# The first batches' preparation in an order of its own, ahead of the attention's regular periods

**Profiler page.** One profiled execution on the slowest core, in us unless ns is written; L12 is line 12 of the kernel. 1 busy time (PEld: TensorE's weight loads), 2 busy tenths in 40 slices (PEclk: granted clock), 3 DMA queues, 4 the chain that ended last, 5 costly groups with the idle time before them and its releaser, 6 DMA issues. The chain is left out here.

```text
span 1012.2 us, 22830 instructions
## 1 busy us (share of the span) xinstructions
PE 932.9 (92%) x7535; PEld 786.6 (78%) x7535; DVE 721.6 (71%) x2185; ACT 518.8 (51%) x1498; POOL 470.4 (46%) x660
## 2 busy tenths in 40 slices
PE   2999999999999999988999999999999974499997
PEld 1888888888888788976888899998898962256664
DVE  2689999999998675875567677777676665555552
ACT  1788888888888677644333344333344314012111
POOL 6576777677765467764022222123321222344432
PEclk9999999999999899998999999999999995599999
DMA  9301000100000112228000012300000007211110
GB/s 257 110 19 36 19 20 19 36 19 19 22 17 3 37 57 73 89 61 254 28 1 1 1 48 79 120 15 5 19 1 1 1 19 293 96 35 36 40 37 7
DMA packets 39540, 51.90 MB, mean 51 GB/s; under 512 B 6027, under 2 KB 35488, under 8 KB 39426
## 3 DMA queue, kind: packets, MB, share of 16 engines
q1 hardware_dynamic: 37410, 45.82, 14.5%
q0 software_dynamic: 2016, 4.64, 1.6%
HBM read 46.74 MB, written 4.62 MB: 51 GB/s over the span
## 5 line engine op out<-in xcount | busy, mean ns | idle before, releaser
L622 ACT ACTIVATE cx<-cT,nmax 112x375 f32<-112x375 f32 x256 | 153.3, 601 | 10.7 <-DVE nmax L814 8.4
L806 DVE CUSTOM_DVE_ANT_0 cT<-ps,maskf 112x375 f32<-112x375 f32 x256 | 128.1, 542 | 10.4 <-PE ps L341 9.6
L2020 POOL TENSOR_TENSOR tr<-hT,wihT 128x448 f32<-128x448 f32 x24 | 28.1, 1171 | 212.9 <-ACT wihT L1716 212.9
L354 PE MATMUL pt<-ident,cx 112*125 112x112 f32 x768 | 122.9, 284 | 3.3 <-DVE eT L822 1.7
L354 PEld LDWEIGHTS pt<-ident,cx 112*125 112x125 f32 x768 | 101.0, 188 | 26.4 <-issue 17.6
L1689 ACT ACTIVATE e<-pc,nb,kr 125x112 f32<-125x112 f32 x144 | 62.0, 441 | 53.2 <-DVE nb L1799 53.2
L2214 PE MATMUL e_ph<-e_up,e_xT 128*128 x168 | 81.0, 607 | 1.7 <-DVE e_xT L2437 1.7
L1559 PEld LDWEIGHTS pc<-qT,cT 128*125 128x125 f32 x576 | 68.3, 189 | 3.2 <-ACT e L1689 1.2
L1570 PE MATMUL pu<-cx,e 125*112 125x257 f32 x288 | 70.4, 382 | 0.0
L932 DVE SCALAR_TENSOR_TENSOR x_ext<-ps,gates,x_ext 112x256 f32<-112x256 f32 x128 | 52.8, 477 | 24.7 <-PE ps L516 24.5
L2312 ACT ACTIVATE e_th<-e_ph 128x512 f32<-128x512 f32 x21 | 12.5, 597 | 112.8 <-PE e_ph L2214 112.8
(11 more groups left out here) (348 smaller groups left out, 2702.1 us busy)
## 6 DMA issues: line engine op xcount, KB each, us to landing
e_up<-in_up_dram SPq DMA_DIRECT2D x8, 1024.0 KB, 13.9
ctxT<-in_ctxT_dram SPq DMA_DIRECT2D x16, 375.0 KB, 3.0
cx<-in_ctx_dram SPq DMA_DIRECT2D x48, 125.0 KB
cT<-in_ctxT_dram SPq DMA_DIRECT2D x16, 375.0 KB
rows<-in_ctx_dram SPq DMA_DIRECT2D x12, 375.0 KB
down<-in_down_dram SPq DMA_DIRECT2D x8, 512.0 KB, 7.5
down<-in_w_dram SPq DMA_DIRECT2D x2, 1024.0 KB, 12.1
x_rows<-x_ext SPq DMA_DIRECT2D x4, 455.0 KB, 3.4
```

The lines of the kernel that those rows point to most:

```text
L354: m = pe.transpose(pt[:KP, j % 2, kt * S:(kt + 1) * S], ex[:, i % RING, kt * KP:(kt + 1) * KP], ident[:S, :S])
L622: act.activation(ex[:, i % RING, :], sm[:, i % RING, :], ACT.Exp, bias=nmax[par][:, i % H:i % H + 1], accum_out=esum[par][:, h:h + 1]).the ...
L806: dve.tensor_tensor_reduce(sm[:, i % RING, :], ps[:S, j, 0:KEYS], maskf[par][:], 1.0, -3.4028234e38, ALU.mult, ALU.max, mx[par][:, i % H:i ...
```

**Timings so far.**

| what | value |
|---|---|
| median of 3 runs | 1012.8 us |
| profiled execution, its own time | 1014.26 us |
| span of that execution | 1012.2 us |
| TensorE busy | 932.9 us (92%) |
| VectorE, ScalarE, GpSimd busy | 721.6, 518.8, 470.4 us |
| TensorE busy from 120 to 280 us | 157.73 of 160 us |
| TensorE busy from 0 to 30 us | 9.4 of 30 us |
| GpSimd's split of context batch 0 | from 15.11 to 17.64 us |
| GpSimd's split of query batch 0 | from 20.70 to 22.63 us |
| all large loads of the start landed by | about 32 us |

**Task.**

```python
def _L0_xattn_ref(q, k, v, mask, Wq, bq, Wk, bk, Wv, bv, Wo, bo):
    qh = jnp.einsum('bsd,hdk->bhsk', q, Wq) + bq[None, :, None, :]
    kh = jnp.einsum('bsd,hdk->bhsk', k, Wk) + bk[None, :, None, :]
    vh = jnp.einsum('bsd,hdk->bhsk', v, Wv) + bv[None, :, None, :]
    scores = jnp.einsum('bhsk,bhtk->bhst', qh, kh) / dk ** 0.5
    scores = jnp.where(mask[:, None, :, :], scores, jnp.float32(-1e-06))
    attn = jax.nn.softmax(scores, axis=-1)
    out = jnp.einsum('bhst,bhtk->bhsk', attn, vh)
    ...
    return out @ Wo + bo

x = x + _L0_xattn_ref(_layernorm(x), ctx_1024, ctx_1024, mask, ...)
x = x + _L0_ffn_ref(_layernorm(x), ...)     # 8 experts, all computed, top 2 gated
x = x + _L1_xattn_ref(_layernorm(x), ctx_1024, ...)   # slots, 3 GRU rounds
x = x + _L1_ffn_ref(_layernorm(x), ...)     # 8 experts, routed
```

**Patch.** GpSimd, VectorE, ScalarE and TensorE each get the steps of the first batches written out ahead of their loops. The statistics and normalisation of batches 0 and 1 and the split of context 0 come before GpSimd's clearing of the two value tiles; VectorE takes the statistics before the weight splits; TensorE transposes batch 0 as soon as the identity is made and forms its queries as soon as the weights land. GpSimd's loop then starts at b = 0. The amount of work is the same.

```diff
--- before.py
+++ after.py
@@ -537,8 +537,10 @@
                                   start=(o == 0), stop=(o == DC - 1))
             m.then_inc(folded, 1)
 
-        pe.wait_ge(made, 11)
+        pe.wait_ge(made, 10)
+        turn_x(0)
         pe.wait_ge(w_in, 16 * NW)
+        queries(0)
         pe.wait_ge(w_lo, 2)
         for b in PERIODS:
             k = 4 * b
@@ -565,7 +567,8 @@
             turn(k + 2, 0)
             score(k + 3)
             turn(k + 2, 1)
-            turn_x(b + 2)
+            if b > -2:
+                turn_x(b + 2)
             keys(b + 1, 0)
             turn(k + 2, 2)
             attend(b, 0)
@@ -578,7 +581,8 @@
             keys(b + 1, 1)
             turn(k + 3, 2)
             turn(k + 3, 3)
-            queries(b + 2)
+            if b > -2:
+                queries(b + 2)
         gated_bias(B - 3)
         logits(B - 2)
         attend(B - 1, 1)
@@ -657,6 +661,8 @@
             if not is_batch(b):
                 return
             act.wait_ge(*pf_done(f"V{n}", b))
+            if b < 2 and n == 0:
+                act.wait_ge(made, 11)
             src, dst = bank(f"V{n}", b), v[b % 2]
             nt = 2 if n == 0 else 1
             to = dst[:, 2 * n:2 * n + nt, :].rearrange("k t (g q d) -> k (t g) q d", q=4, d=DK)[:, :, 0:4:3, :]
@@ -725,6 +731,7 @@
         def second_hi(es):
             act.activation(w2s[0][:, es, :], w2[:, es, :], ACT.Copy).then_inc(w_hi, 1)
 
+        x_up(0)
         act.wait_ge(w_in, 16 * NW)
         for parts, whole in ((wks, wk), (wvs, wv)):
             act.activation(parts[0][:], whole[:], ACT.Copy).then_inc(w_hi, 1)
@@ -751,7 +758,8 @@
             gate_exp(b - 2)
             copy(k + 2, 1)
             exp(k + 2, 3)
-            x_up(b + 2)
+            if b > -2:
+                x_up(b + 2)
             keys_up(b + 1, 0)
             keys_hi(b + 1, 0)
             exp(k + 3, 0)
@@ -992,6 +1000,8 @@
         dve.wait_ge(shifted, 3)
         dve.tensor_copy(shiftq[:], shift[:, 0:1].to_broadcast([P, S])).then_inc(made, 1)
         dve.wait_ge(x_in, 16)
+        stats(0)
+        stats(1)
         for n, (parts, whole) in enumerate(((wks, wk), (wvs, wv))):
             dve.wait_ge(w_hi, n + 1)
             dve.tensor_tensor(parts[1][:], whole[:], parts[0][:].bitcast(F32), ALU.subtract).then_inc(w_lo, 1)
@@ -1032,7 +1042,8 @@
             mask_max(k + 3, 3)
             copy(k + 2, 2)
             negate(k + 3, 2)
-            stats(b + 3)
+            if b > -2:
+                stats(b + 3)
             copy(k + 2, 3)
             gates_up(b - 2)
             mask_max(k + 4, 0)
@@ -1276,11 +1287,23 @@
         for part in (*ctxs[0], *ctxs[1]):
             pool.memset(part[:, :, KEYS:KW].bitcast(F32), 0.0)
         pool.memset(onesk[:], 1.0)
+        root(0)
+        normalise(0)
+        split(0)
+        root(1)
+        normalise(1)
         pool.wait_ge(made, 10)
         for par in range(2):
             m = pool.memset(v[par][:], 0.0)
         m.then_inc(made, 1)
-        for b in PERIODS:
+        part_queries(0)
+        split_queries(0)
+        keys_lo(0, 0)
+        convert(0)
+        centroid_roots()
+        root(2)
+        split(1)
+        for b in range(B):
             keys_lo(b, 1)
             norms(b - 2)
             part_queries(b + 1)
@@ -1289,8 +1312,6 @@
                 bias(b)
             normalise(b + 2)
             split_queries(b + 1)
-            if b == -1:
-                centroid_roots()
             convert(b + 1)
             root2(b - 1)
             normalise2(b - 1)
```

**After the run.** New time over old: 0.9951, so close to no change.

| | before | after |
|---|---|---|
| median of 7 runs each | 1012.84 us | 1008.41 us |
| ratio of the two, 95% interval | | 0.9951 (0.9936 to 0.9967) |
| span of the profiled execution | 1012.2 us | 1007.1 us |
| first score matmul | 25.74 us | 20.35 us |
| last score matmul of the attention | 337.5 us | 332.2 us |

What follows compares the result with a forecast made beforehand. With TensorE almost always busy once attention runs, GpSimd's early list sets the first score and so the start: 25.74 to near 20.1 us, 5.6 us earlier. 1012.8 - 5.6 = 1007.2 us, range 1004.9 to 1010.0.

Steps and rivals of the forecast that it cites:

- the first scores decide: Start of the attention: TensorE is almost always busy afterwards, so the first scores count; from 25.74 to near 20.1 us.
- the rest of the kernel shifts with them: After the first scores: TensorE's load is unchanged, so the 5.6 us shift should reach the end.
- GpSimd's list: GpSimd's early steps, context 0's split to the keys' low part: from about 8.0 to about 20 us, setting the first score.
- the root of batch 1: GpSimd's early work, between the split of context 0 and normalising batch 1: about 0.9 us.
- the old delay: Kernel before: batch 0's rows normalised only at 12.63 us, as VectorE took statistics after weight splits awaiting weights at 8.39 us.
- The way to the other side: Periods 0 and 1: loads or context 1 splits asked for too early, TensorE waits, about 1013.5 us; within 0.3%: 0.10.
- the rest of x: Early loads: the next context and the remaining x land before they are asked for; everything large has landed by 32 us.

**Why the prediction was right, and what its reason left out.**

**What bounds the start.** The prediction said that the first scores decide, and that the rest of the kernel shifts with them. That held. The first score came at 20.35 us instead of 25.74, the last score of the attention at 332.2 instead of 337.5, and the span fell by 5.1 us. With 2.7 us of clearing added to GpSimd's early work the first score came 2.9 us later and the last one 2.4 us later, and the ratio to the kernel before rose from 0.9951 to 0.9975. In nine traces with first scores from 19.10 to 25.74 us the attention took 311.3 to 312.1 us from first to last score.

**The main cause.** GpSimd's list of early work sets the first score, and it starts at 4.2 us instead of 11.6 us, because VectorE takes the statistics of the first batches before the weights land. The first score came 5.4 us earlier and not 7.4. From its start to the masking of the queries the list now takes 11.5 instead of 6.3 us, as it contains the clearing of the values (2.7 us), the rows of batch 1 (1.2 us) and a wait for the context's mask (1.1 us); from the masking to the first score it takes 4.6 instead of 7.9 us. With the statistics alone put back behind the weight splits (and ScalarE's copy that hangs on them), the changed kernel's first score fell back from 20.35 to 25.36 us: GpSimd stood idle for 7.7 us. The early statistics are needed for the gain, but they are not all of it, as told below.

**GpSimd's list.** The prediction added up GpSimd's steps from the split of context 0 to the low part of the keys, from 8.0 us to about 20, with the first score at 20.1. In the trace the same list runs from 7.64 to 20.20 us, with the first score at 20.35. One term was too small: the root of batch 1 took 1.6 us, from 10.15 to 11.76, instead of 0.9, as its two steps took 0.67 and 0.86 us beside VectorE's weight splits. The context landed 0.4 us earlier than assumed and gave part of that back.

**What the reason left out.** The prediction gave one reason for the old delay, that VectorE came to the statistics late. That is needed but does not suffice. With the early statistics put into the kernel before and nothing else, the profiled execution had its first score at 25.29 us, because two things that the prediction did not name took their place: TensorE waited for the weights' low parts before it turned batch 0, and VectorE made these low parts beside GpSimd's context split in 3.7 us instead of 1.3. Other executions of that kernel gained about 3 us at the same clock (spans of 1008.4 to 1009.4 us against 1012.05), still little more than half of the whole. Either of two other parts of the change brings most of the rest. With TensorE's early transposition and queries added the first score came at 21.25 us. With GpSimd's new order added instead, TensorE and ScalarE as before, it came at 20.49 us, as GpSimd then clears the values while the queries are made. With both it is 20.35 us, so beside GpSimd's new order the early steps of TensorE and ScalarE bring 0.14 us in the traces; an estimate that allows for the mask's earlier landing there (7.27 against 7.64 us) is 0.5 us.

A third thing the prediction did not name is the keys' path. In the old order GpSimd masks the queries before it normalises batch 1, and TensorE makes the keys of batch 0 only when it has turned batch 1. From the masking to the first score this takes 7.9 us, and GpSimd's last step waits there for the keys' high part (0.58 us in the kernel before). In the new order it takes 4.6 us.

**The time.** Predicted were 1007.2 us in a range of 1004.9 to 1010.0; measured 1008.41. The gain was put at 5.6 us. The trace shows 5.4 us at the first score and 5.1 us in the span, and the medians show 4.4. The difference between 5.1 and 4.4 is within what single runs differ by: 1010.30 to 1015.69 us in six of the seven runs of the kernel before, and 1004.87 to 1009.18 us for the changed one. Part of that is the granted clock: the fastest run of the changed kernel had a mean of 0.971, the other six 0.965. At 0.965 the median spans of the two kernels are 1012.05 and 1006.45 us, 5.6 us apart.

**The way to the other side** was that the earlier periods would ask for loads or context splits too soon. It did not happen. But the prediction also said that the rest of x lands before it is asked for, and that did not hold: VectorE stood waiting for it for 4.68 us, until 17.03 us. It cost nothing, as VectorE's next work, the first maxima at 21.86 us, waited for TensorE's scores. The attention took 311.8 us from first to last score in both kernels.

**What stays open.** With the early statistics alone the five runs spread from 1008.20 to 1014.02 us and the median lay 3 us under that of before, while the trace, of the slowest of them, shows a gain of 0.45 us at the start. With GpSimd's context split also held back until the weight splits were done, the first score came at 22.45 us and the median was 1010.51 us, so that the stretched splits explain that one trace. Why the other runs were faster is not shown. It is likely that the weights had landed earlier and VectorE was first: ScalarE's first split, which waits for the weights, began at 8.92 us in that trace and at 7.84 to 8.52 us in the seven others in which it waited for them.

**What to carry to other kernels.**

At the start of a pipeline, list for each engine the steps up to the first steady work, with what each really waits for; a step that needs only an early load should not stand in program order behind one that needs a late load. Moving one such step may bring little by itself when another engine's early wait, or two engines working beside each other, takes over as the limit (here 0.45 us in one trace and about 3 us in other runs, of 5.4): follow the chain on through the next engine before putting a price on it. Idle time ahead of the chain is the place for work such as clearing: with the 2.7 us of clearing moved into GpSimd's first idle time the changed kernel's first score came another 1.25 us earlier.

**What the runs showed of the hardware.**

**VectorE and GpSimd stretch each other.** VectorE's subtraction over 128x512 float32, with both inputs in SBUF, took 0.69 us with GpSimd idle and 1.34 to 2.12 us when GpSimd split the context at that time. Where GpSimd's subtraction over 128x750 had begun before it, in the changed kernel and in three variants of it, that one kept its 1.64 or 1.65 us and VectorE's ended 0.55 us behind it. In the kernel with the early statistics alone it began while VectorE's was still running and took 1.96 us. GpSimd's 112x1 addition took 0.67 instead of 0.23 us. With the context split held back the two VectorE steps took 0.69 us each again.

The Trainium skill, "SBUF — State Buffer", section "Who interferes with whom", says that a VectorE instruction with two SBUF inputs contends with a GpSimd instruction that reads SBUF, and that issue order decides who waits. The traces agree with the first. With the second they agree where GpSimd was first (1.64 us kept). One row differs: with the early statistics alone VectorE's began at 9.58 us and GpSimd's cast at 9.92 us, yet the cast took its usual 0.81 us and VectorE's took 1.69 us.

**A stretch at half clock that one trace did not have.** Just behind the attention TensorE's granted clock falls to 0.50, which is 1.2 GHz, after a stretch in which it was busy 3.46 of 5 us. The listing by windows gives for each stretch its length, the busy time of the five engines, then the granted clock, the DMA share and GB/s. First the kernel before, then the changed kernel with VectorE's statistics put back behind the weight splits:

```profile
340.00:345.00 5.00, 3.46 (x38) 2.65 (x30) 2.71 (x12) 3.65 (x12) 4.75 (x8) 0.93 0.00 0
345.00:350.00 5.00, 5.00 (x56) 3.83 (x56) 1.95 (x7) 0.36 (x2) 3.69 (x4) 0.50 0.27 85
```

```profile
340.00:345.00 5.00, 3.46 (x22) 2.45 (x22) 2.74 (x12) 3.26 (x12) 4.75 (x8) 1.00 0.00 0
345.00:350.00 5.00, 3.81 (x63) 3.32 (x64) 3.01 (x8) 3.12 (x5) 3.20 (x4) 1.00 0.31 100
```

In the second the clock stayed at 1.00 in this stretch after the same 3.46 us. The dense experts' second products began at 355.8 us in the first and 353.1 us in the second, 2.8 us apart when not rounded, though the last scores were only 0.5 us apart. So 2.3 us of that kernel's lead in its trace (span 1007.7 us) arose in this stretch, where the clock differs and the change has no part. Another 1.7 us of lead came in the routed experts' set-up: there the granted clock from 840 to 880 us was 0.50 before and 0.60 in this kernel, and one load was waited for 0.6 us less (5.15 against 5.74 us). Differences of this kind should not be read as those of an early reordering.

**The first matmuls are slow at a clock listed as full.** In the changed kernel the same group of four score matmuls of 376 columns took 0.55 us at 21.31 us and 0.33 us at 26.14 us, while the granted clock of the stretch is listed as 1.00. So the first 26 us are read here from the durations of matmuls and not from that column.
